# Causal attention over 16 heads in a two-layer model: a shared output bank with reordered heads, and part of the output projection in the drain of the last head

## The edit

The output bank of a head is used in two halves of 256 columns, one for each of two pairs of query tiles, and ScalarE copies both halves at once: four copies a head, where there were eight. In each head's stream the value groups, the turns, the exponentials, the maxima and the cast of the next head's queries (a_query_hi) change places. In the drain of the last head, five of the eight token tiles are projected over the first seven pairs of heads; their last pair is added when the last head is normalised, and tiles 5 to 7 are projected over all eight pairs after that. The halves of these tiles get places of their own (OTS, OTS4, O7H, O7L), those of tiles 5 and 6 are made by GpSimd, half of the last head's normalisation goes to VectorE, and its last reciprocals come earlier in the drain. The split of W2 goes to the front of the last head on GpSimd. The first split of the feed-forward weights goes between the layer norm's steps. VectorE's last two heads are written out behind its loop.

```diff
-        OTH, OTL = place(143, ("OTH", [P, 2, H1 // 2, P], F32R), ("OTL", [P, 2, H1 // 2, P], F32R))
+        (OTS,), (OTS4,) = place(143, ("OTS", [P, 8, H1 // 2, P], F32R)), place(191, ("OTS4", [P, 2, H1 // 2, P], F32R))
+        (O7H,), (O7L,) = place(16, ("O7H", [P, 5 * P], F32R)), place(20, ("O7L", [P, 5 * P], F32R))
...
+        OUT_COLS = (slice(0, 4, 3), slice(1, 3))
+        OUT_SIDE = [int(PAIRS[i] > PAIRS[i ^ 1]) for i in range(4)]
...
-            if b == 0:
-                past(pe, "a_oc", 8 * h + 2 * pair)
+            if b == 0 and pair % 2 == 0:
+                past(pe, "a_oc", 4 * h + pair)
             slot = n % 5
             for k in (2 * b, 2 * b + 1):
                 final = k == 2 * j + 1
                 c, skip = 256 * (k % 2), P if final else 0
-                o = PS[:, O_BANK, skip:256]
+                o = PS[:, O_BANK, 256 * OUT_SIDE[pair] + skip:256 * OUT_SIDE[pair] + 256]
...
                 a_values(pe, g, q, 3)
+                a_values(pe, g, q, 4)
                 a_transpose(pe, g, 6)
             a_scores(pe, h, p, 2)
             if not early:
                 a_transpose(pe, g, 7)
             a_scores(pe, h, p, 3)
             if not early:
-                a_values(pe, g, q, 4)
                 a_transpose(pe, g, 8)
             a_scores(pe, h, p, 4)
             if not early:
-                a_transpose(pe, g, 9)
                 a_values(pe, g, q, 5)
                 a_values(pe, g, q, 6)
                 a_values(pe, g, q, 7)
+                a_transpose(pe, g, 9)
             a_transpose(pe, h, 0)
             a_scores(pe, h, p, 5)
             a_transpose(pe, h, 1)
             if not early:
                 a_values(pe, g, q, 8)
                 a_values(pe, g, q, 9)
+            a_scores(pe, h, p, 6)
             a_transpose(pe, h, 2)
-            a_scores(pe, h, p, 6)
-            a_transpose(pe, h, 3)
             a_scores(pe, h, p, 7)
             if early:
                 pe.wait_ge(sem("kv_hi"), 2)
                 pe.wait_ge(sem("kv_lo"), 1)
+            a_transpose(pe, h, 3)
             a_values(pe, h, p, 0)
             a_values(pe, h, p, 1)
             a_transpose(pe, h, 4)
...
             a_transpose(pe, h, 5)
             a_values(pe, h, p, 2)
             a_values(pe, h, p, 3)
+            a_values(pe, h, p, 4)
+            pe.wait_ge(sem("w2_lo"), 4)
+            o1_project(pe, 0)
             a_transpose(pe, h, 6)
             a_transpose(pe, h, 7)
-            a_values(pe, h, p, 4)
+            o1_project(pe, 1)
             a_transpose(pe, h, 8)
             a_transpose(pe, h, 9)
-            for n in range(5, GROUPS):
-                a_values(pe, h, p, n)
+            a_values(pe, h, p, 5)
+            a_values(pe, h, p, 6)
+            a_values(pe, h, p, 7)
+            a_values(pe, h, p, 8)
+            a_values(pe, h, p, 9)
+            o1_project(pe, 2)
+            o1_project(pe, 3)
+            o1_project(pe, 4)
+            for tt in range(O1_EARLY):
+                o1_last_pair(pe, tt)
...
-        def a_out(act, h, p, pair):
-
-            act.wait_ge(sem("a_pv"), GROUPS * h + DONE[pair])
-            past(act, "a_on", 2 * (h - 1) + 1 + pair // 2)
-            j = PAIRS[pair]
-            cols, o = slice(256 * j, 256 * j + 256), PS[:, O_BANK, 0:256]
-            nc.scalar.copy(QT[ring_rows(p), bass.ds(h - p, 1), cols].rearrange("p o t -> p (o t)"), o[ring_rows(p)])\
-                .then_inc(sem("a_oc"), 1)
-            nc.scalar.copy(OC[ring_rows(p), cols], o[ring_rows(1 - p)]).then_inc(sem("a_oc"), 1)
+        def a_out(act, h, p, part):
+
+            act.wait_ge(sem("a_pv"), GROUPS * h + DONE[2 * part + 1])
+            past(act, "a_on", 2 * (h - 1) + 1 + part)
+            r, o = ring_rows(p), PS[:, O_BANK, :].rearrange("p (j t) -> p j t", j=2)
+            main = QT[r, bass.ds(h - p, 1), :].rearrange("p o (j t) -> p (o j) t", j=4)
+            nc.scalar.copy(main[:, OUT_COLS[part]], o[r]).then_inc(sem("a_oc"), 1)
+            corr = OC[r, :].rearrange("p (j t) -> p j t", j=4)
+            nc.scalar.copy(corr[:, OUT_COLS[part]], o[ring_rows(1 - p)]).then_inc(sem("a_oc"), 1)
 
         def act_head_1(act, h, p, early=False, final=False):
             g, q = h - 1, 1 - p
             if not early:
                 a_turned_hi(act, g, q, 4)
                 a_exp(act, g, q, 7)
+            if not final:
+                a_query_hi(act, h + 1, q)
+            if not early:
                 a_turned_hi(act, g, q, 5)
             a_exp(act, h, p, 0)
+            a_exp(act, h, p, 1)
             if not early:
                 a_turned_hi(act, g, q, 6)
                 a_out(act, g, q, 0)
-            a_exp(act, h, p, 1)
-            if not early:
                 a_turned_hi(act, g, q, 7)
             a_exp(act, h, p, 2)
             if not early:
                 a_turned_hi(act, g, q, 8)
-                a_out(act, g, q, 1)
             a_exp(act, h, p, 3)
-            if not final:
-                a_query_hi(act, h + 1, q)
             if not early:
                 a_turned_hi(act, g, q, 9)
             a_exp(act, h, p, 4)
             a_turned_hi(act, h, p, 0)
-            if not early:
-                a_out(act, g, q, 2)
             a_turned_hi(act, h, p, 1)
             a_exp(act, h, p, 5)
+            if final:
+                o1_hi(act, 0)
+            if not early:
+                a_out(act, g, q, 1)
             a_turned_hi(act, h, p, 2)
-            if not early:
-                a_out(act, g, q, 3)
+            a_exp(act, h, p, 6)
             a_turned_hi(act, h, p, 3)
-            a_exp(act, h, p, 6)
 
         def act_drain(act, h, p):
             a_turned_hi(act, h, p, 4)
             a_exp(act, h, p, 7)
             a_turned_hi(act, h, p, 5)
+            o1_hi(act, 1)
+            o1_hi(act, 2)
             a_turned_hi(act, h, p, 6)
+            a_turned_hi(act, h, p, 7)
             a_out(act, h, p, 0)
-            a_turned_hi(act, h, p, 7)
+            o1_hi(act, 3)
             a_turned_hi(act, h, p, 8)
+            a_turned_hi(act, h, p, 9)
+            o1_hi(act, 4)
             a_out(act, h, p, 1)
-            a_turned_hi(act, h, p, 9)
-            a_out(act, h, p, 2)
-            a_out(act, h, p, 3)
+            o1_last_hi(act)
+            for tt in range(O1_EARLY, NT):
+                o1_hi(act, tt)
...
             a_max(dve, h, p, 1)
             if not early:
+                a_weights(dve, g, q)
                 a_turned_lo(dve, g, q, 6)
             a_max(dve, h, p, 2)
             if not early:
-                a_weights(dve, g, q)
                 a_turned_lo(dve, g, q, 7)
             a_max(dve, h, p, 3)
             if not early:
...
             a_max(dve, h, p, 4)
             if not early:
                 a_turned_lo(dve, g, q, 9)
+            a_max(dve, h, p, 5)
             a_turned_lo(dve, h, p, 0)
-            a_max(dve, h, p, 5)
             a_turned_lo(dve, h, p, 1)
+            a_max(dve, h, p, 6)
             a_turned_lo(dve, h, p, 2)
-            a_max(dve, h, p, 6)
+            a_max(dve, h, p, 7)
             a_turned_lo(dve, h, p, 3)
-            a_max(dve, h, p, 7)
 
         def dve_drain(dve, h, p):
-            for n in range(4, GROUPS):
-                a_turned_lo(dve, h, p, n)
+            a_turned_lo(dve, h, p, 4)
+            a_turned_lo(dve, h, p, 5)
+            o1_lo(dve, 0)
             a_weights(dve, h, p)
-
-        def a_out_sum(pool, h, p, part):
-
-            pool_wait(pool, "a_oc", 8 * h + 4 + 4 * part)
+            o1_lo(dve, 1)
+            o1_lo(dve, 2)
+            a_turned_lo(dve, h, p, 6)
+            a_turned_lo(dve, h, p, 7)
+            a_turned_lo(dve, h, p, 8)
+            a_turned_lo(dve, h, p, 9)
+            o1_lo(dve, 3)
+            a_out_sum(dve, nc.vector, h, p, 1)
+            o1_last_lo(dve)
+            o1_lo(dve, 4)
+
+        def a_out_sum(eng, ops, h, p, part):
+
+            wait = (lambda name, value: eng.wait_ge(sem(name), value)) if ops is nc.vector else \
+                (lambda name, value: pool_wait(eng, name, value))
+            wait("a_oc", 4 * h + 2 + 2 * part)
             rows = ring_rows(p)
-            js = slice(1, 3) if part else slice(0, 4, 3)
+            js = OUT_COLS[part]
             o = QT[rows, bass.ds(h - p, 1), :].rearrange("p o (j b t) -> p (o j) b t", j=4, b=2)[:, js]
             c = OC[rows, :].rearrange("p (j b t) -> p j b t", j=4, b=2)[:, js]
             l = LB[rows, :].rearrange("p (t j b) -> p j b t", j=4, b=2)[:, js]
-            nc.gpsimd.tensor_tensor(c, o, c, ALU.add).then_inc(sem("a_os"), 1)
-            if part == 0:
-                pool_wait(pool, "a_lb", 16 * h + 16)
-            pool_wait(pool, "a_os", 2 * h + part + 1)
-            nc.gpsimd.tensor_tensor(o, c, l, ALU.mult).then_inc(sem("a_on"), 1)
+            last = ops is nc.vector
+            ops.tensor_tensor(c, o, c, ALU.add).then_inc(sem("a_os_last" if last else "a_os"), 1)
+            if part == 0 or last:
```

(124 more changed lines are left out.)

## The computation

```python
# layer 1's attention, the part that the change touches (x: [1, 1024, 256])
x = _layernorm(x)
q_latent = x @ wq_down                      # 192
kv_latent = x @ wkv_down                    # 64
q = concat([(q_latent @ wq_nope), rope(q_latent @ wq_rope)])    # per head, H = 16
k = concat([(kv_latent @ wk_nope), rope(kv_latent @ wk_rope)])
v = (kv_latent @ wv_up).reshape(b, t, H, D)
scores = jnp.einsum('bthd,bshd->bhts', q, k) * scale
scores = jnp.where(causal[None, None], scores, jnp.finfo(scores.dtype).min)
probs = jax.nn.softmax(scores, axis=-1)
out = jnp.einsum('bhts,bshd->bthd', probs, v).reshape(b, t, H * D)
return out @ wo
# the whole model
x = x + _L0_attn_ref(_layernorm(x), ...)    # linear attention, 16 heads
x = x + _L0_ffn_ref(_layernorm(x), ...)     # 16 experts and a shared part
x = x + _L1_attn_ref(_layernorm(x), ...)
x = x + _L1_ffn_ref(_layernorm(x), ...)     # gate, up, silu, down
```

## Where the time went without the edit

| | before |
|---|---|
| time, median of 3 runs | 866.91 us (866.45 to 867.88) |
| profiled execution: its own time | 866.65 us |
| profiled execution: span | 864.9 us |
| granted TensorE clock, mean | 0.974 |
| PE busy | 752.6 us (87%) |
| DVE busy | 620.4 us (72%) |
| ACT busy | 564.1 us (65%) |
| POOL busy | 437.1 us (51%) |
| PE's share of the chain that ended last | 58% |

### Profiler output for the unedited kernel

One profiled execution on the slowest core, in us unless ns is written; L12 is line 12 of the kernel. 1 busy time (PEld: TensorE's weight loads), 2 busy tenths in 40 slices (PEclk: granted clock), 3 DMA queues, 4 the chain that ended last, 5 costly groups with the idle time before them and its releaser, 6 DMA issues.

```text
span 864.9 us, 16911 instructions
## 1 busy us (share of the span) xinstructions
PE 752.6 (87%) x5080; PEld 624.4 (72%) x5080; DVE 620.4 (72%) x1077; ACT 564.1 (65%) x1177; POOL 437.1 (51%) x469
## 2 busy tenths in 40 slices
PE   2917888889779999999889599999999999959898
PEld 1615666667557899988677488888887888849687
DVE  5496999999777978883699566666666666647663
ACT  4446888788526566644547688888888888853350
POOL 5164565656433334430489356577656766752320
PEclk9977999999999999999999899999999999999999
DMA  4006000000029200000000000000000000020001
GB/s 133 1 0 244 2 1 0 0 0 1 2 90 232 80 0 0 0 1 1 1 1 0 1 14 14 24 12 12 12 17 20 12 12 13 24 100 24 1 1 49
DMA packets 9001, 24.96 MB, mean 29 GB/s; under 512 B 3392, under 2 KB 6208, under 8 KB 8256
## 3 DMA queue, kind: packets, MB, share of 16 engines
q1 hardware_dynamic: 8960, 24.45, 9.0%
HBM read 23.33 MB, written 1.11 MB: 28 GB/s over the span
## 4 chain that ended last, share of the span: by engine, by line
PE 58%; DVE 16%; ACT 13%; issue 9%; POOL 2%; DMA 1%; ACTq 1%; DVEq 0%; SPq 0%; POOLq 0%
PE PS L151 8%; PE PS L152 7%; PE PS L153 7%; PE PS L836 4%; PE PS L852 3%; PE PS L819 3%; PE PS L298 3%; PE PS L853 3%; PE PS L814 3%; PE PS L815 3%; ACT PB L947 2%; DVE AL L375 2%; ACT PTH L954 2%; PE PS L302 2%; PE PS L561 2%
## 5 line engine op out<-in xcount | busy, mean ns | idle before, releaser
L1027 DVE TENSOR_TENSOR PTL<-PS,PTH 128x512 fp32r<-128x512 f32 (+1 forms) x160 | 101.3, 633 | 89.3 <-ACT PTH L954 88.6
L947 ACT ACTIVATE PB<-PS,NM 128x1024 f32<-128x1024 f32 (+7 forms) x128 | 95.3, 744 | 16.0 <-DVE NM L1015 14.2
L954 ACT CAST PTH<-PS 128x512 fp32r<-128x512 f32 (+1 forms) x160 | 86.7, 542 | 28.8 <-PE PS L836 28.0
L1015 DVE TENSOR_REDUCE NM<-PS 128x1 f32<-128x1024 f32 (+7 forms) x128 | 95.8, 749 | 11.4 <-PE PS L819 11.4
L350 ACT ACTIVATE AT<-PS 128x512 f32<-128x512 f32 (+1 forms) x160 | 86.2, 589 | 12.8 <-PE PS L264 12.7
L836 PE MATMUL PS<-IDF,PB 128*128 128x128 f32 x576 | 90.7, 276 | 2.2 <-DVE PTL L1027 2.2
L814 PE MATMUL PS<-KH,QH 128*128 128x512 f32 (+1 forms) x192 | 76.0, 396 | 14.3 <-ACT PB L947 7.4
L852 PE MATMUL PS<-PTH,KVS 128*128 128x256 f32 x320 | 79.6, 282 | 10.1 <-ACT RT L964 6.6
L819 PE MATMUL PS<-KH,QL 128*128 128x512 f32 (+1 forms) x192 | 76.1, 396 | 0.0
L349 ACT ACTIVATE AH<-PS 128x512 fp32r<-128x512 f32 (+1 forms) x112 | 65.1, 582 | 16.8 <-PE PS L264 16.7
L853 PE MATMUL PS<-PTL,KVS 128*128 128x256 f32 x320 | 75.6, 281 | 0.0
(11 more groups left out here) (287 smaller groups left out, 2247.5 us busy)
## 6 DMA issues: line engine op xcount, KB each, us to landing
LB<-l_rows SPq DMA_DIRECT2D x16, 256.0 KB, 3.5
WO<-in_wo SPq DMA_DIRECT2D x1, 3072.0 KB, 29.5
UP<-in_up SPq DMA_DIRECT2D x1, 2560.0 KB, 8.8
DOWN<-in_down SPq DMA_DIRECT2D x1, 2560.0 KB, 14.6
WQN<-in_wqn SPq DMA_DIRECT2D x1, 1536.0 KB, 6.7
WV<-in_wv SPq DMA_DIRECT2D x1, 1536.0 KB, 14.8
GU<-in_gu SPq DMA_DIRECT2D x1, 1536.0 KB, 7.2
X<-in_x SPq DMA_DIRECT2D x2, 512.0 KB, 3.9
```

The source lines that it names most:

```text
L947: nc.scalar.activation(p_view(i), s_view(i), ACT.Exp, bias=stat(NM, p, i), accum_out=stat(LS, p, i))\
L954: nc.scalar.copy(PTH[:, n % 5, 0:w], PS[:, PT_BANKS[n % 2], 0:w]).then_inc(sem("a_ph"), 1)
L1015: nc.vector.tensor_reduce(stat(NM, p, i), s_view(i), axis=AX.X, op=ALU.max, negate=True).then_inc(sem("a_m"), 1)
L1027: nc.vector.tensor_tensor(PTL[:, slot, 0:w], PS[:, PT_BANKS[n % 2], 0:w], f(PTH[:, slot, 0:w]), ALU.subtract)\
```

## On the chip

The kernel now needs 3.5% less time.

The kernel after takes 836.36 us (834.92 to 837.75, median of 4) against 867.17 us before; the ratio is 0.9645, with a 95% interval of 0.962 to 0.9669. The profiled execution spans 833.3 us, against 864.9 us.

The account below looks back on a forecast made before the run. TensorE, nearly full, was taken to bound the heads, and VectorE's residual sum and layer norm the tail behind the last pair; 866.9 - 9 (heads) - 11 (tail) = 847 us, 8 times in 10 between 836 and 859.

Parts of the forecast that it names:

- the heads: Sixteen heads of layer 1: about two thirds of TensorE's visible idle time goes, 0.6 us a head, 9 us over fifteen.
- Both parts: The heads of layer 1, 9 us shorter, and the stretch from the last head's drain to the feed-forward, 11 us shorter.
- the tail: From the last head's drain to the feed-forward: early projections fill the normaliser's wait, VectorE then limits; 11 us shorter.
- the wait for the normaliser: In the last head's drain: five tiles of 21 matmuls, 12.6 us, fill it; 87 matmuls, 10.4 us, remain instead of 192.
- ScalarE's load: In the heads: the shared bank makes one copy of two (x52 at 368 ns), counted within the heads' 9 us.
- One reading of the trace: In fourteen heads: 3.4 us of TensorE's idle time before value matmuls waits for the low half of the probabilities.
- The way to the other side: Query cast ahead of the first exponential lengthens heads by 15.6 us, tail gives only 9: 873.5 us; chance of slower 0.08.

## Review

### Why the prediction was right in kind, and too small in the heads

The prediction was 847 us, with 836 to 859 as its range; 836.4 us was measured, at the very edge. Two of the four runs (834.9 and 835.0 us) lie below the range, so that the median is still inside it is luck. Both parts have the forecast sign; the tail has the forecast size, and the heads gave twice theirs.

**The tail was sized rightly.** The step said that the wait for the normaliser would be filled by five tiles' projection, that VectorE's residual sums and layer norm would then need some 15 us behind the last pair, and that the tail would be 11 us shorter. From the first maximum of the last head to the feed-forward the traces show 63.10 us before and 52.44 us after, 10.7 us less. None of it was won ahead of the first residual sum: from the first maximum to it are 36.67 us before and 36.89 us after, and one of the five projections, that of tile 4, did not fit into the wait. All of it lies behind, from the first residual sum to the feed-forward: 26.43 us before, 15.55 us after, and VectorE, which was said to become the limit there, is busy for 14.85 us of the 15.55. One cost of the kernel before was not in the sum: its projection began behind a pause of TensorE of 6.4 us, at the lower of the clock's two levels (1.2 GHz of 2.4), and its first matmuls of 256 columns came every 0.21 us until 782.4 us and every 0.12 us after that. The granted clock from 778 to 783 us was 0.56; that of the whole stretch was 0.95 before and 1.00 after. (The Trainium skill, "TensorE: Matmul & The Clock Gate", section "Wait — 56ns, not 53.3ns?", gives the distance of back-to-back matmuls as the columns over 1.2 GHz, and over 2.4 GHz plus 2.5 ns at the higher level; for 256 columns that is, as an estimate, 0.213 and 0.109 us, and the trace agrees with both to about 0.01 us.) The row of that stretch of the kernel before (stretch, length, then busy us and instructions of PE, PEld, DVE, ACT, POOL, the granted clock, DMA share, GB/s):

```profile
778.00:783.00 5.00, 4.53 (x23) 4.56 (x24) 2.79 (x2) 0.01 (x1) 1.71 (x1) 0.56 0.33 135
```

**The heads are the step that failed, by their size.** The prediction took TensorE's visible idle time in fourteen heads, 13.6 us of waits for an exponential and for the output bank, and let two thirds of it go: 0.6 us a head, 9 us in all. A head became 1.34 us shorter, 18.7 us over fourteen periods, and 1.1 us more between heads 0 and 1. Two things were left out. First, all of the idle time went, 13.5 us of it, down to 0.07 us. Second, each stop has a price that no idle time shows: the busy time of the same 1682 matmuls fell from 234.03 to 228.73 us, 5.3 us over 28 stops, 0.19 us a stop on the average. Nor did the prediction name the step without which the gain does not come: it spoke of the shared bank, of fewer copies and of the place of the query cast, and not of the second exponential's place ahead of the copies.

**The main cause: neither the shared bank nor the order, as they were tried, shortens a head by more than 0.12 us alone; the two together shorten it by 1.34 us.** ScalarE does its work in a fixed order, and TensorE waits for it twice within a few us: at its fourth score (which needs the second exponential), some 4 us after a head's first maximum, and at its value groups (which need the copies out of the output bank), some 7 and 11 us after it in the kernels that stop there. Where one of the two was made shorter alone, the other grew, as the runs with one alone, with both, and with one taken back show:

- with the shared bank but the old order, the kernel with the new tail took 855.9 us, a head 17.56 us against 17.68 before: the wait for the exponential was gone, and the waits for the bank had grown from 7.5 us to the 13.5 us that the trace names (14.3 us of idle time in all);
- with the new order but four hand-overs a head it took 873.7 us, a head 18.86 us, with 25.9 us of stops at the bank;
- with both, a head takes 16.34 us, and the new heads with the old tail took 846.7 us, 20.4 us less than the kernel before;
- moving the second exponential ahead of the copies, alone in the kernel before, made it 0.3% slower (869.5 us): the waits for the exponential went, those for the bank rose from 7.5 to 17.3 us;
- moving it back behind the copies, alone in the kernel after, cost 15.3 us (851.7 us): TensorE stopped once in each head, 10.8 us in all, and its busy time for the same matmuls rose by 3.7 us.

The shared bank makes it possible that the two can both be early: by the code, the value group after the first pair needs no copy at all, so the copies may come behind the exponential, and in the kernel after the exponential is ready 1.3 us before the score and the copies 1.7 us before the value group that waits for them. The Trainium skill ("PSUM — Partial Sum Buffer", section "PSUM bank collisions raise a hardware error") says that no two engines may touch one bank in the same quadrant of partitions at once, even in different columns. That would be why TensorE can't write the half that is already copied while ScalarE still reads the other; no run here shows it.

**ScalarE's load was not the cause.** The prediction counted it as a gain that one copy replaces two. With each copy split in two again, at the same places and with the same two hand-overs, the kernel took 835.2 us and a head 16.36 us, as with whole copies. That put back only 3.1 us of the 13.5 us of busy time that ScalarE lost in these heads (211.38 to 197.90). But with the second exponential behind the copies ScalarE was busy for 198.07 us, as in the kernel after, and a head took 17.38 us. So the place of its work set the time, and not the amount.

**One reading of the trace was wrong.** The prediction took 3.4 us of the idle time as a wait for the low half of the probabilities. In the heads where the trace names that subtraction, the one that ends last belongs to another group, the stopped group's own halves were ready 3.9 us before, and the copy out of the bank ends within 0.1 us of the subtraction; in the next head the same stop is put down to the copy. All 7.5 us were the bank's.

**The way to the other side did not come.** It was said that the cast of the next head's queries, moved to the start of a head, would lengthen each head by its 1.04 us. The cast takes as long as before (1046 ns, against 1037), and TensorE has no stop in these heads. What that move is worth by itself was not measured, nor which of the other exchanges in the order are needed; of the order, only the place of the second exponential was tried alone. Nor is it shown that no other place of the four copies would let the new order gain without the shared bank.

### What to carry to other kernels

When an engine that is nearly full stops for two different operations of one other engine, count the two waits as one: moving either operation forward can lengthen the wait for the other, as it did here, until something (here a buffer handed over half as often) gives both of them slack. Here all of it then went at once, and with it the part of each stop that shows as busy time and not as idle time; compare busy time for the same number of instructions as well. A wait that changes its name from one round of a loop to the next while its place and length stay is one wait, and the code says which.

### What the runs showed of the hardware

A stop of TensorE costs more than the pause. In a stream a matmul of 256 columns starts 0.12 us after the one before it and is recorded for 0.28 us; a stop loses that overlap, 0.16 us as an estimate from these two figures, and the first matmul after it is recorded with 0.33 to 0.39 us. Against the 228.73 us without a stop, the busy time of the same 1682 matmuls was longer, per stop, by

- 0.19 us with 28 stops in the kernel before (234.03 us), and 0.17 us with 28 when the second exponential was moved ahead of the copies in it (233.51 us);
- 0.26 us with 14 stops when the second exponential was moved back behind the copies in the kernel after (232.42 us);
- 0.33 us with 28 stops with the new order but four hand-overs a head (237.99 us);
- 0.10 us with 27 stops of over 0.1 us with the shared bank but the old order (231.54 us).

So it is no fixed price. TensorE's own order of work differs from that of the kernel after in all of these but the one with 14 stops, and which share of the spread comes from that is not shown.
